# Deformable sampling in an image tokenizer: weights over all pixels, or indirect gathers of four corners

### What is the reference?

```python
def conv2d(x, w, b, stride):
    out = jax.lax.conv_general_dilated(x, w, (stride, stride), 'VALID', dimension_numbers=('NCHW', 'OIHW', 'NCHW'))
    return out + b[None, :, None, None]
...
def deform_conv(x, offset, w, b):
    B, C, H, W = x.shape
    Ho, Wo = (offset.shape[2], offset.shape[3])
    KK = K * K
    off = offset.reshape(B, KK, 2, Ho, Wo)
    ...
    py = base_y[None, None, :, None] + kh[None, :, None, None] + off[:, :, 0]
    px = base_x[None, None, None, :] + kw[None, :, None, None] + off[:, :, 1]
    y0 = jnp.floor(py)
    x0 = jnp.floor(px)
    wy = py - y0
    wx = px - x0

    def corner(yc, xc):
        yi = yc.astype(jnp.int32)
        xi = xc.astype(jnp.int32)
        valid = (yi >= 0) & (yi < H) & (xi >= 0) & (xi < W)
        yi = jnp.clip(yi, 0, H - 1)
        xi = jnp.clip(xi, 0, W - 1)
        v = jax.vmap(lambda img, a, c: img[:, a, c])(x, yi, xi)
        return v * valid[:, None].astype(x.dtype)
    v00 = corner(y0, x0)
    v01 = corner(y0, x0 + 1)
    v10 = corner(y0 + 1, x0)
    v11 = corner(y0 + 1, x0 + 1)
    ...
    sampled = v00 * (1 - wy_) * (1 - wx_) + v01 * (1 - wy_) * wx_ + v10 * wy_ * (1 - wx_) + v11 * wy_ * wx_
    out = jnp.einsum('bckhw,ock->bohw', sampled, w.reshape(w.shape[0], C, KK))
    return out + b[None, :, None, None]
```

### Which lines change?

The transposed pixels are now stored to a bordered image in DRAM (34 x 34 pixels, four images at a time). The entry of a pixel holds its 96 channels and those of the pixel below it, so that 1536 bytes from one entry on are the four corners of a sample. The border is blanked once at the start. The 2 x 128 samples of a tap and a pair of images are reckoned with one sample to a partition: the positions are transposed, rounded down and clipped, and give an entry number and four corner weights. GpSimd gathers, by one indirect DMA per tap, 128 entries. ScalarE multiplies the first corner by its weight, VectorE adds the other three, TensorE transposes the result, and ScalarE copies it to `tk_samp`. The loops over pairs are unrolled. The order of work on each engine is: preparation of pair j + 1, then the blend of pair j. The lines that are removed stand in the kernel above; these are the added ones that matter:

```diff
+    ENTRY, SIDE = 2 * CS, IMG_W + 2
...
+            def load(b):
+                if b >= 2:
+                    sp.wait_ge(S["stem"], b - 1)
+                sp.dma_start(pat[:, b % 2, :], d["patches"][b]).then_inc(S["patch"][b % 2], 16)
+            def store(b):
+                u, whole = b % 2, b % 4 * (SIDE * SIDE * ENTRY)
+                sp.wait_ge(S["tcopy"], b * 4 + 4)
+                if b >= 4:
+                    sp.wait_ge(S["mixed"], (b // 2 - 1) * TAPS)
+                for a in range(4):
+                    dst = bass.AP(image.tensor, whole + ((a + 1) * SIDE + 1) * ENTRY,
+                                  [[ENTRY, IMG_W], [4 * SIDE * ENTRY, YCH], [1, ENTRY]])
+                    sp.dma_start(dst, hT[a * IMG_W:a * IMG_W + IMG_W, u, :, :, :].rearrange("p i e c -> p i (e c)")
+                                 ).then_inc(S["img"][u], 16)
+                sp.dma_start(bass.AP(image.tensor, whole + ENTRY + CS, [[ENTRY, IMG_W], [1, CS]]),
+                             hT[0:IMG_W, u, 0, 0, :]).then_inc(S["img"][u], 16)
+            load(0)
+            load(1)
+            words = 4 * SIDE * SIDE * ENTRY // P
+            for at0 in range(0, words, 8 * D):
+                n = min(8 * D, words - at0)
+                sp.dma_start(bass.AP(image.tensor, at0 * P, [[n, P], [1, n]]), k.nought[:, 0:n]).then_inc(S["blank"], 16)
+            sp.wait_ge(S["blank"], 16 * ((words + 8 * D - 1) // (8 * D)))
+            for b in range(B):
+                store(b)
+                if b + 2 < B:
+                    load(b + 2)
+        @block.gpsimd
+        def _(pool):
+            for j in range(PAIRS):
+                pool.wait_ge(S["where"], j + 1)
                 for u in range(2):
...
+                    pool.wait_ge(S["img"][u], (j + 1) * 80)
+                for t in range(TAPS):
+                    if j:
+                        pool.wait_ge(S["mixed"], (j - 1) * TAPS + (t // 4 + 1) * 4)
+                    nc.gpsimd.indirect_dma_start(
+                        out=four[:, t, :, :].rearrange("p e c -> p (e c)"), out_offset=None,
+                        in_=image,
+                        in_offset=bass.IndirectOffsetOnAxis(ap=entry[:, j % 2, t:t + 1], axis=0)).then_inc(got[t], 16)
...
+            def stem(b):
+                pe.wait_ge(S["patch"][b % 2], b // 2 * 16 + 16)
+                if b:
+                    pe.wait_ge(S["bn"], b)
                 for n in range(2):
...
+                    mm = nc.tensor.matmul(ps_stem[n][0:CS, :], stem_w[:, :], pat[:, b % 2, n * 512:n * 512 + 512],
                                           start=True, stop=True)
                 mm.then_inc(S["stem"], 1)
 
...
+            def pixels(b):
                 pe.wait_ge(S["leaky"], b + 1)
...
+                for n in range(4):
+                    if b * 4 + n >= 2:
+                        pe.wait_ge(S["tcopy"], b * 4 + n - 1)
+                    for i in range(2):
+                        for e in range(2):
+                            lo = (2 * n + i) * P + e * IMG_W
+                            mm = nc.tensor.transpose(ps_t[n % 2][:, (2 * i + e) * CS:(2 * i + e) * CS + CS],
+                                                     h1[:, b % 2, lo:lo + P], k.ident[0:CS, 0:CS])
+                    mm.then_inc(S["tr"], 1)
+            def offsets(j):
+                if j:
+                    pe.wait_ge(S["pxy"], j)
+                taps = h1[:, :, 0:HW].rearrange("c u (a e b f) -> c e f u a b", a=8, e=4, b=8)
                 for t in range(TAPS):
...
+                    mm = nc.tensor.matmul(ps_off[0:OFFC, 0:P].rearrange("o (u a b) -> o u a b", u=2, a=8),
+                                          off_w[:, t, :], taps[:, t // 4, t % 4],
                                           start=(t == 0), stop=(t == TAPS - 1))
                 mm.then_inc(S["off"], 1)
...
+                pe.wait_ge(S["pxy"], j + 1)
+                if j:
+                    pe.wait_ge(S["where"], j)
+                nc.tensor.transpose(ps_at, pxy[:, :, :].rearrange("o u s -> o (u s)"),
+                                    k.ident[0:OFFC, 0:OFFC]).then_inc(S["turned"], 1)
+            def prepare(j):
+                stem(2 * j)
+                stem(2 * j + 1)
+                pixels(2 * j)
+                pixels(2 * j + 1)
+                offsets(j)
 
             def deform(j):
...
+                for g in range(4):
+                    pe.wait_ge(S["mixed"], j * TAPS + 4 * g + 4)
+                    if j * 4 + g >= 2:
+                        pe.wait_ge(S["scopy"], j * 4 + g - 1)
+                    for i in range(4):
+                        mm = nc.tensor.transpose(ps_s[g % 2][0:CS, i * P:i * P + P], mix[:, 4 * g + i, :],
+                                                 k.ident[:, :])
+                    mm.then_inc(S["st"], 1)
+                pe.wait_ge(S["scopy"], j * 4 + 4)
+                if j:
+                    pe.wait_ge(S["bn2"], j)
                 for t in range(TAPS):
...
+                    mm = nc.tensor.matmul(ps_dcn[:, 0:D], samp[:, t, :], dcn_w[:, t, :], start=(t == 0),
+                                          stop=(t == TAPS - 1))
                 mm.then_inc(S["dcn"], 1)
 
...
+            pe.wait_ge(S["consts"], 112)
+            prepare(0)
+            for j in range(PAIRS):
+                if j + 1 < PAIRS:
+                    prepare(j + 1)
                 deform(j)
...
+            def prepare(j):
+                for b in (2 * j, 2 * j + 1):
+                    act.wait_ge(S["stem"], b + 1)
+                    if b:
+                        act.wait_ge(S["leaky"], b)
+                    for n in range(2):
+                        a = nc.scalar.activation(pre[:, n * 512:n * 512 + 512], ps_stem[n][0:CS, :], ACT.Identity,
+                                                 bias=sh1[:, :], scale=inv1[:, :])
+                    a.then_inc(S["bn"], 1)
+                for b in (2 * j, 2 * j + 1):
+                    if b >= 2:
+                        act.wait_ge(S["img"][b % 2], b // 2 * 80)
+                    for n in range(4):
+                        act.wait_ge(S["tr"], b * 4 + n + 1)
+                        nc.scalar.activation(hT[:, b % 2, 2 * n:2 * n + 2, :, :].rearrange("p i e c -> p (i e c)"),
+                                             ps_t[n % 2][:, 0:4 * CS], ACT.Copy).then_inc(S["tcopy"], 1)
+            def samples(j, g):
+                act.wait_ge(S["st"], j * 4 + g + 1)
+                if j and g == 0:
+                    act.wait_ge(S["dcn"], j)
+                nc.scalar.activation(samp[:, 4 * g:4 * g + 4, :].rearrange("c t s -> c (t s)"), ps_s[g % 2][0:CS, :],
+                                     ACT.Copy).then_inc(S["scopy"], 1)
+            prepare(0)
+            for j in range(PAIRS):
+                if j + 1 < PAIRS:
+                    prepare(j + 1)
+                for g in range(4):
+                    if j:
+                        act.wait_ge(S["st"], (j - 1) * 4 + g + 1)
+                    for t in range(4 * g, 4 * g + 4):
+                        act.wait_ge(got[t], j * 16 + 16)
+                        a = nc.scalar.activation(mix[:, t, :], four[:, t, 0, :], ACT.Copy,
+                                                 scale=corner[:, j % 2, t, 0:1])
+                    a.then_inc(S["half"], 1)
+                    if g:
+                        samples(j, g - 1)
+                samples(j, 3)
...
+            def prepare(j):
+                w = j % 2
+                for b in (2 * j, 2 * j + 1):
+                    dve.wait_ge(S["bn"], b + 1)
+                    if j:
+                        dve.wait_ge(S["off"], j)
+                    nc.vector.scalar_tensor_tensor(h1[:, b % 2, 0:HW], pre[:, :], 0.01, pre[:, :], ALU.mult,
+                                                   ALU.max).then_inc(S["leaky"], 1)
+                dve.wait_ge(S["off"], j + 1)
+                if j:
+                    dve.wait_ge(S["turned"], j)
+                nc.vector.scalar_tensor_tensor(pxy[:, :, :], ps_off[0:OFFC, 0:P].rearrange("o (u s) -> o u s", u=2),
+                                               offb[:, 0:1], grid[:, :].unsqueeze(1).broadcast_to([OFFC, 2, 64]),
                                                ALU.add, ALU.add).then_inc(S["pxy"], 1)
...
+                dve.wait_ge(S["turned"], j + 1)
+                ps = ps_at.rearrange("p (t a) -> p t a", a=2)
+                ch.link(nc.vector.tensor_scalar(at[:, 0], ps, -2.0, 33.0, ALU.max, ALU.min))
+                ch.link(nc.vector.tensor_scalar(at[:, 0], at[:, 0], -0.5, ROUND, ALU.add, ALU.add))
+                ch.link(nc.vector.tensor_scalar(at[:, 0], at[:, 0], -ROUND, -1.0, ALU.add, ALU.max))
+                ch.link(nc.vector.tensor_scalar(at[:, 0], at[:, 0], float(IMG_W - 1), None, ALU.min))
+                ch.did(nc.vector.scalar_tensor_tensor(flat[:, :], at[:, 0, :, 0], float(SIDE), at[:, 0, :, 1], ALU.mult,
+                                                      ALU.add))
```

(133 more changed lines are left out.)

31 lines of the change are left out of this document (6 added, 25 removed).

### What did one profiled run look like?

The page is one execution under the profiler, slowest core; times in us unless marked ns, Lnnn a source line. Parts: engine busy times, 40 slices in busy tenths (PEclk is TensorE's granted clock), DMA queues, the critical chain, the costliest instruction groups (busy, mean ns, idle before and its releaser), DMA issues. The chain is left out here.

```text
span 3449.1 us, 58686 instructions
## 1 busy us (share of the span) xinstructions
PE 2743.1 (80%) x16936; PEld 2226.2 (65%) x16936; DVE 2028.1 (59%) x4177; ACT 1560.3 (45%) x3189; POOL 882.3 (26%) x554
## 2 busy tenths in 40 slices
PE   5888886962668888999998893857689999569996
PEld 2444443441368888888998882456466666469996
DVE  3444444137869988998998994974453544531113
ACT  4666572010047777777787771431123323013333
POOL 0000000000037778777777871000000000000001
PEclk9878877775579999999999996978767777579998
DMA  3111013101079888998998882086000000010000
GB/s 80 44 44 44 29 39 90 43 1 40 9 189 219 217 209 216 219 229 216 220 234 216 210 207 47 9 140 120 13 1 1 0 0 1 3 51 17 7 0 30
DMA packets 241534, 319.29 MB, mean 93 GB/s; under 512 B 92185, under 2 KB 178724, under 8 KB 239238
## 3 DMA queue, kind: packets, MB, share of 16 engines
q1 hardware_dynamic: 192294, 255.18, 27.3%
q0 software_dynamic: 49152, 62.95, 10.5%
HBM read 272.45 MB, written 44.79 MB: 92 GB/s over the span
## 5 line engine op out<-in xcount | busy, mean ns | idle before, releaser
L1111 POOL DMA_INDIRECT sum_scratch<-ro_y,ro_target x256 | 493.4, 1927 | 176.8 <-DMA sum_scratch<-ro_y,ro_target 92.2
L1217 PE MATMUL bank<-ro_wc_hl,ro_h_hi 128*128 128x384 f32 x1536 | 471.9, 374 | 0.2 <-DVE ro_wc_hl L1344 0.2
L1122 POOL DMA_INDIRECT ro_xq<-table_scratch,ro_source x256 | 356.6, 1393 | 217.2 <-DMA ro_source<-slots_scratch 132.2
L1219 PE MATMUL bank<-ro_wc_hl,ro_h_lo 128*128 128x192 f32 x1536 | 391.5, 255 | 0.0
L1245 ACT ACTIVATE ro_hT<-bank,ro_b 128x256 f32<-128x256 f32 x768 | 350.2, 481 | 13.3 <-PE bank L1196 2.5
L1219 PEld LDWEIGHTS bank<-ro_wc_hl,ro_h_lo 128*128 128x128 f32 x1536 | 302.0, 197 | 0.0
L1217 PEld LDWEIGHTS bank<-ro_wc_hl,ro_h_hi 128*128 128x128 f32 x1536 | 297.6, 194 | 0.4 <-DVE ro_wc_hl L1344 0.4
L306 PE MATMUL bank<-tk_wt,tk_hT 128*96 128x512 f32 x512 | 259.7, 670 | 37.9 <-DVE tk_wt L427 37.7
L1332 DVE TENSOR_TENSOR ro_h_lo<-ro_hT,ro_h_hi 128x512 fp32r<-128x512 f32 x384 | 266.1, 693 | 13.1
L1192 PE MATMUL bank<-ro_ga_hi,ro_wa_hi 128*128 128x256 f32 x768 | 223.4, 291 | 36.4 <-ACT ro_hT L1245 31.5
L2214 ACT ACTIVATE x_hT<-bank,x_b 128x384 f32<-128x384 f32 x192 | 111.7, 582 | 243.3 <-PE bank L2183 243.3
(11 more groups left out here) (394 smaller groups left out, 6462.6 us busy)
## 6 DMA issues: line engine op xcount, KB each, us to landing
ro_wc<-in_w SPq DMA_DIRECT2D x128, 576.0 KB
ro_wa<-in_w SPq DMA_DIRECT2D x128, 384.0 KB
ro_wb<-in_w SPq DMA_DIRECT2D x256, 192.0 KB
tk_pos<-positions_scratch SPq DMA_DIRECT2D x16, 1024.0 KB, 4.9
filters_scratch<-hz SPq DMA_DIRECT2D x2, 3456.0 KB, 20.2
hy_T<-filters_scratch SPq DMA_DIRECT2D x24, 288.0 KB
hy_T<-filters_scratch SPq DMA_DIRECT2D x24, 252.0 KB
hy_T<-filters_scratch SPq DMA_DIRECT2D x24, 216.0 KB
```

The lines of the kernel that those rows point to most:

```text
L1111: nc.gpsimd.indirect_dma_start(out=d["sum"], out_offset=bass.IndirectOffsetOnAxis(ap=target[:, w, i:i + 1], axis=0), in_=y[:, w, i, :], in ...
L1122: nc.gpsimd.indirect_dma_start(out=xq[:, w, i, :], out_offset=None, in_=d["table"], in_offset=bass.IndirectOffsetOnAxis(ap=source[:, w, i: ...
L1217: nc.tensor.matmul(ps[:, 0:2 * D], hh, wc_hl[:, w, m, :, :].rearrange("p a d -> p (a d)"), start=(m == 0), stop=False)
L1219: mm = nc.tensor.matmul(ps[:, 0:D], hl, wc_hl[:, w, m, 0, :], start=False, stop=(m == MC - 1))
```

### What were the times without the change?

| | before |
|---|---|
| time, median of 3 runs | 3430.05 us (3419.29 to 3446.2) |
| the profiled execution | 3451.07 us, span 3449.1 us |
| PE busy in the whole span | 2743.1 us (80%) |
| DVE busy | 2028.1 us (59%) |
| ACT busy | 1560.3 us (45%) |
| POOL busy | 882.3 us (26%) |
| last store of a pair by the tokenizer | 110.5 us (pair 0), 549.8 us (pair 7) |
| granted TensorE clock, mean | 0.834 of full speed |

### Faster or slower?

The kernel now needs 3.2% less time.

| | before | after |
|---|---|---|
| median of 4 runs | 3424.67 us (3410.26 to 3446.2) | 3325.14 us (3317.28 to 3337.18) |
| profiled execution | 3451.07 us | 3323.55 us |
| span | 3449.1 us | 3321.6 us |
| tokenizer's last store of a pair starts | 549.8 us | 410.2 us |
| stage behind it (norm, retention attention), from its first to the next norm's first statistics | 550.8 to 734.3 us | 411.2 to 616.8 us |

The time is 0.9678 of before, with a 95% interval of 0.9638 to 0.9717, which answers to some 110 us less; the two medians of the table alone lie 99.5 us apart. The forecast was 3300 us. One gather fetches the 128 samples of one tap, 64 for each of the two images of a pair.

What follows compares the result with a forecast made beforehand. A serial cycle across the engines was to bound the tokenizer: parts sum to 43 us, 45 with latencies, against 62.8. Seven cycles save 125 us, the last pair some 10, giving 3300 us, range 3262 to 3368.

Steps and rivals of the forecast that it cites:

- Main cause: Tokenizer: removing Abs, Relu, weight products and sampling matmuls takes a pair of images from 62.8 to 45 us.
- ScalarE paces the kernel before: Tokenizer before: ScalarE's Abs, Relu and norm are 21.3 us an image, TensorE's sampling matmuls 16.2, each waiting for the other.
- A serial cycle, with every engine preparing the next pair before it blends this one: Changed tokenizer: preparation, blend and final matmuls follow one another, sum 43 us a pair, 45 with hand-over latencies.
- The gathers are hidden: Changed tokenizer: 16 gathers take 17 to 22 us on GpSimd, behind the blend's rest, the tail and next preparation.
- The way to the slower side: Tokenizer gathers of 4 us or more, in a row with blend and preparation: 64 us a pair, kernel 3470; slower 0.03.
- The blend at 12 us: Tokenizer blend: 48 VectorE operations over 96 elements, about 0.25 us each, 12 us in all.
- The final matmuls at 5.5 us: End of a tokenizer pair: final matmuls take 32.8 / 6 = 5.5 us, from rows of the kernel before.
- The offsets at 5 us: Tokenizer preparation: the offsets of a pair take 5 us of the cycle.
- the position arithmetic: Tokenizer preparation: some 17 tiny VectorE operations on sample positions take 4 us a pair.
- 2 us put on top for latencies: Tokenizer cycle: hand-over latencies between engines raise the sum of 43 us to 45.
- The ends of the stage: Tokenizer ends: pair 0 ends near 110 us as before; the last pair, without preparation ahead, adds some 10 us gain.

### Why was the prediction right, and which of its terms were off?

The forecast was 3300 us with a range of 3262 to 3368; the kernel took 3325.14 us, 0.9678 of before. The direction and the main cause were right. Two terms of the sum were too small, one came out right by luck, and errors at the two ends of the stage made up for the small terms.

- **Main cause.** The sampling by weights over all 1024 pixels cost 62.8 us for each pair of images, with ScalarE, VectorE and TensorE in lockstep. Gathers of four corners leave a chain of 47.3 us. In the two traces the tokenizer's last store moved from 549.8 to 410.2 us, 139.6 us earlier, and a second trace of the kernel before had it at 549.7. The change also unrolls the loops over pairs, and no run separates that. In the trace of the kernel before TensorE has five waits in a pair (232.5 to 295.6 us), 11.5 us in all; each of them ended with VectorE's work, none with the loop's own.
- **ScalarE paces the kernel before: not what its trace shows.** From 155 to 215 us ScalarE was at work for 37.58 us of 60 and TensorE for 48.42, and up to 440 us ScalarE waited 115.1 us for the stem's matmuls, while the sampling matmuls ran for 16 us in a row without a pause. TensorE was the nearest to being full. No sum rests on this, since the 62.8 us were measured and not added up, and no run tested it.
- **A serial cycle, with every engine preparing the next pair before it blends this one: right.** The seven parts of a period stand in a row in the timeline and fill it. With the offsets computed twice, the period grew from 47.3 to 54.3 us, all of the work added, and the kernel took 3378.72 us. With two of VectorE's three corner additions left out it fell to 41.6 us and the kernel took 3269.08 us; of 8.1 us taken out 2.4 came back as waits for ScalarE, which scales the first corner.
- **The gathers are hidden: right.** They were forecast at 17 to 22 us for 16 and took 1.25 us from issue to issue, 20 us in all. With every gather left out, the period stayed at 47.25 us and the kernel took 3327.53 us. The way to the slower side, gathers of 4 us each for rows twice as long as those of the retention stage, never came near; the rows are 1536 bytes against 1152, a third longer and not twice. Its price of 64 us a pair is also that of the 16 gathers by themselves: in a row with a blend and a preparation, as it was told, they would have made a pair some 100 us long.
- **The blend at 12 us, from a line through the durations of two longer VectorE operations: right in the number, by luck.** The line gave 0.25 us for one addition over 96 elements. One takes 0.313 us in the trace, but each starts 0.25 us after the one before it, so 48 of them took 12.12 us. The line was too low for one addition, and the overlap of neighbours, which it left out, made up for that.
- **The final matmuls at 5.5 us: mis-sized.** They took 7.9 us on the average (63.4 / 8), since the clock was not what it had been. The forecast carried their time over from a kernel in which they followed 16 us of large matmuls at a granted clock of 1.00. Here they start at 0.50 and run at 1.00 only near their end. With twelve spare matmuls in the waits of each pair the clock was at 1.00 from the blend on, they took 5.47 us, and the kernel 3297.04 us. The Trainium skill says on the page "TensorE: Matmul & The Clock Gate", in "HAM oscillation — how this bites in real kernels", that waits between short groups of matmuls bring the clock back to its lower level each time. The trace agrees in that the clock stood at 0.50 over the blend's waits, from 273 to 283 us, but these did not bring it down: it was at 0.50 before them, in 7.24 us of offset matmuls without a pause, and the fall that the trace shows, at some 297 us, came in the second stem, behind a wait of 1.6 us. On the same page the Trainium skill says in "Part 4: PE-mode transpose" that transposes don't count as a busy TensorE in the same way; no run here had transposes alone for long enough to show it.
- **The offsets at 5 us: mis-sized.** They took 7.24 us. The profile before had 53.1 us for 14 images with 64 columns each, 3.8 us an image, and twice that for a pair's 128 columns would have been 7.6. Both sizes ran at a clock of 0.50. The forecast's own terms add up to 42.5 us, which it rounded to 43; these two were 2.4 and 2.2 us short, and the other terms came out right within 1 us (the position arithmetic took 3.3 us instead of 4). Together that gives about the 47.3 us, where the forecast, with 2 us put on top for latencies, had 45.
- **The ends of the stage made up for it, by luck.** Seven periods shorter by 62.8 - 47.3 us give 108.5 us, where 125 had been forecast. But the last pair, without a preparation ahead of its blend, took 23.3 us, 24 less than a period where 10 had been forecast, and pair 0's final matmuls ended at 102.3 us where pair 0 had been forecast to end near 110. So the tokenizer gained 139.6 us where 135 had been forecast (taken from 3430 this is 3295, given as 3300).
- **What the miss of 25 us comes from is not settled.** In the two traces the tokenizer gained more than forecast, so it does not come from there. The gain in the profiles is 3451.07 - 3323.55 = 127.5 us, in all runs it is some 110 us. The kernel before is not the same each time: its executions lay between 3410.26 and 3463.05 us, and the two with a trace kept, 3451.07 and 3463.05 us, are among the longest. These two agree within 0.1 us on the tokenizer's last store and differ in the stages behind it (183.5 and 197.6 us in the next one). So, as far as these traces go, what the tokenizer gained and the whole did not lies in the stages behind it, where the two kernels are the same; no trace of a shorter execution was kept that could say in which. Nor is it shown that a lower clock is handed on to the next stage: it took 205.6 us in the changed kernel and 183.5 before, but 197.6 in the second trace of the kernel before.

### What carries over to other kernels?

When work is taken off one engine, write down the new chain through all of them in program order; here each part of a period of 47.3 us followed the one before, and adding 7.1 us to one part or taking gathers out of another showed at once which of them count. A matmul's duration read from a row holds only at the clock and beside the neighbours that it had there: ask what TensorE will have done just before it after the change. Indirect gathers of 128 rows of 1536 bytes, prefetched one group behind the buffers' release, cost this chain nothing.

### What did the hardware show that was not expected?

- Matmuls without a pause did not always raise the clock. With the offsets computed twice, TensorE ran 64 records of the form 96 x 128 columns into 32 outputs back to back for 14.3 us, and the granted clock stayed at 0.50 (first stretch below, of that kernel); matmuls of 96 x 512 into 128 outputs raised it within the 7.8 us of a group of twelve records (second and third, the kernel with twelve spare matmuls).

```profile
186.00:200.00 14.00, 14.00 (x66) 9.39 (x65) 0.00 (x0) 2.98 (x10) 0.00 (x0) 0.50 0.51 128
```

```profile
216.00:220.00 4.00, 4.00 (x6) 1.63 (x5) 3.64 (x20) 0.00 (x0) 0.00 (x0) 0.50 0.00 0
221.00:223.00 2.00, 2.00 (x6) 0.80 (x5) 1.96 (x10) 0.00 (x0) 0.00 (x0) 1.00 0.00 0
```

- Spare work made the kernel faster: twelve matmuls of 512 columns a pair that compute nothing took it from 3325.14 to 3297.04 us, 0.9585 of the kernel before (0.9542 to 0.9627) against 0.9678 (0.9638 to 0.9717) without them; seven of them made no difference (3326.05 us).
- A gather of 128 rows of 1536 bytes held GpSimd for a median of 948 ns and landed 3.0 us after its issue; one of 128 rows of 1152 bytes, in the retention stage of the kernel before, held it for a median of 1047 ns. The longer rows did not take longer to issue.
